# A long convolution and a mixture of experts: split-precision matmuls replaced by plain float32 matmuls

## The diff under test

All splitting is removed: the float16 and float32r copies, the scales, the class that splits weights. Weights, transposed inputs and hidden values stay float32, and each matmul is issued once in float32. The shared expert's weights are loaded at the start of attention on the queue that then loads the inputs; the routed experts' weights are loaded at the start of the shared stage from ScalarE's queue. Memory of the weights is the same size (two float16 parts before, one float32 now). GpSimd keeps its additions in attention.

```diff
+class Weights:
+    def __init__(self, nc, ctx, s, n, tag):
+        sb = lambda m, sh: ctx.enter_context(nc.sbuf_tensor(tag + m, sh, F32))
+        self.gu = sb("gu", [P, n, s["LB"], 2 * s["F"]])
+        self.down = sb("down", [P, n, s["FB"], s["L"]])
...
+    def load(self, eng, e, gate, up, down):
+        F, FB, whole = self.F, self.FB, (self.FB - 1) * P
+        for k, w in enumerate((gate, up)):
+            eng.dma_start(self.gu[:, e, :, k * F:(k + 1) * F], w.rearrange("(c p) f -> p c f", p=P)).then_inc(self.loaded, 16)
+        eng.dma_start(self.down[:, e, 0:FB - 1, :], down[0:whole, :].rearrange("(c p) l -> p c l", p=P)).then_inc(self.loaded, 16)
+        eng.dma_start(self.down[0:self.last, e, FB - 1, :], down[whole:F, :]).then_inc(self.loaded, 16)
...
         @block.sync
         def _(sp):
+            load_shared(sp)
             sp.dma_start(gate_sb[:, :, :], gate_w.rearrange("(a p) e -> p a e", p=P)).then_inc(gate_loaded, 16)
...
-                for part, dst in enumerate((toep_hi, toep_lo)):
-                    src = bass.AP(kpad, (part * H + 2 * pair + u) * (P + L) + 1, [[1, P], [1, L]])
-                    sp.dma_start(dst[:, u, :].bitcast(F32), src).then_inc(toep_loaded[u], 16)
+                src = bass.AP(kpad, (2 * pair + u) * (P + L) + 1, [[1, P], [1, L]])
+                sp.dma_start(toep[:, u, :], src).then_inc(toep_loaded[u], 16)
...
-                pool.tensor_tensor(kv_lo[:, u, :, :], kv[:, u, :, :], kv_hi[:, u, :, :].bitcast(F32), ALU.subtract)\
-                    .then_inc(kv_lo_done, 1)
...
-                    pe.wait_ge(toep_loaded[u], 32 * pair + 32)
-                    pe.wait_ge(kv_lo_done, h + 1 + 2)
+                    pe.wait_ge(toep_loaded[u], 16 * pair + 16)
+                    pe.wait_ge(kv_done, h + 1 + 2)
...
-                                for k, (w, m) in enumerate(((toep_hi, kv_hi), (toep_hi, kv_lo), (toep_lo, kv_hi))):
-                                    mm = pe.matmul(out, w[:, u, t], m[:, u, r, :].rearrange("p b n -> p (b n)"),
-                                                   start=(ib == 0 and k == 0), stop=(ib == lb and k == 2))
+                                mm = pe.matmul(out, toep[:, u, t], kv[:, u, r, :].rearrange("p b n -> p (b n)"),
+                                               start=(ib == 0), stop=(ib == lb))
...
-                act.activation(kv_hi[:, u, :, :], kv[:, u, :, :], ACT.Copy).then_inc(kv_hi_done, 1)
...
                 for kb in range(LB):
-                    for n, (a, b) in enumerate(((0, gu_hi), (0, gu_lo), (1, gu_hi))):
-                        mm = pe.matmul(out, xT[:, x_slot(w), a, kb, :],
-                                       b[:, bass.ds(e, 1), kb, k * F:(k + 1) * F].rearrange("p a f -> p (a f)"),
-                                       start=(kb == 0 and n == 0), stop=(kb == LB - 1 and n == 2))
+                    mm = pe.matmul(out, xT[:, x_slot(w), kb, :],
+                                   gu[:, bass.ds(e, 1), kb, k * F:(k + 1) * F].rearrange("p a f -> p (a f)"),
+                                   start=(kb == 0), stop=(kb == LB - 1))
...
-                for part in range(2):
-                    for fb in range(FB):
-                        n = P if fb < FB - 1 else LAST
-                        mm = pe.transpose(ps_h[0:n, part, fb, :], h16[:, u, part, fb * P:fb * P + n], ident16[:, :])
+                for fb in range(FB):
+                    n = P if fb < FB - 1 else LAST
+                    mm = pe.transpose(ps_h[0:n, fb, :], hid[:, u, fb * P:fb * P + n], ident[:, :])
...
-                    for k, (a, b) in enumerate(((0, down_hi), (0, down_lo), (1, down_hi))):
-                        mm = pe.matmul(ps_y[:, u, :], hT[0:n, u, a, fb, :],
-                                       b[0:n, bass.ds(e, 1), fb, :].rearrange("p a f -> p (a f)"),
-                                       start=(fb == 0 and k == 0), stop=(fb == FB - 1 and k == 2))
+                    mm = pe.matmul(ps_y[:, u, :], hT[0:n, u, fb, :],
+                                   w_down[0:n, bass.ds(e, 1), fb, :].rearrange("p a f -> p (a f)"),
+                                   start=(fb == 0), stop=(fb == FB - 1))
...
+            if not last:
+                pe.wait_ge(weights.loaded, weights.EACH * (s["E"] if routed else 2))
...
+            if shared:
+                load_routed(act)
             act.sem_inc(hT_done, 2)
...
-                dve.scalar_tensor_tensor(hid[:, u, :], ps_gu[u][:, 1, 0:F],
-                                         scales[:, bass.ds(e, 1), 1:2].rearrange("p a k -> p (a k)"),
-                                         gated[:, u, :], ALU.mult, ALU.mult).then_inc(hid_done, 1)
-                dve.wait_ge(hid_done, n + 2)
-                dve.tensor_reduce(hpeak[:, u, :], hid[:, u, :], AX.X, ALU.max, apply_absolute_value=True).then_inc(small, 1)
...
+                dve.wait_ge(h_turned, n)
+                dve.tensor_tensor(hid[:, u, :], ps_gu[u][:, 1, 0:F], gated[:, u, :], ALU.mult).then_inc(hid_done, 1)
```

More of the change, by code:

```diff
@@ L48, in _ @@
                                base=0, pattern=[[-1, P]], channel_multiplier=1).then_inc(drawn, 1)
[L50 to L54, removed]
     s["passed"] = ctx.enter_context(nc.semaphore("waits_passed"))
-    return ident, ident16
+    return ident
 def pass_waits(eng, s):
@@ L86, in run_skewed @@
         outside(step)
[L91 to L186, removed]
@@ new lines @@
+class Weights:
[3 more added lines that the diff above has]
+        self.down = sb("down", [P, n, s["FB"], s["L"]])
+        self.loaded = ctx.enter_context(nc.semaphore(tag + "w_loaded"))
+        self.F, self.FB, self.last = s["F"], s["FB"], s["F"] - (s["FB"] - 1) * P
+    EACH = 64
+    def load(self, eng, e, gate, up, down):
[4 more added lines that the diff above has]
+        eng.dma_start(self.down[0:self.last, e, FB - 1, :], down[whole:F, :]).then_inc(self.loaded, 16)
@@ L194, in pad_kernels @@
         kp = c.enter_context(nc.sbuf_tensor("kp", [H, P + L], F32))
-        parts = c.enter_context(nc.sbuf_tensor("kp_parts", [H, 2, P + L], F32R))
         dcol = c.enter_context(nc.sbuf_tensor("dcol", [H, 1], F32))
-        loaded, zeroed, added, high_done, low_done, stored = (
-            c.enter_context(nc.semaphore(f"kp_{n}")) for n in ("loaded", "zeroed", "added", "high", "low", "stored"))
+        loaded, zeroed, added, stored = (
+            c.enter_context(nc.semaphore(f"kp_{n}")) for n in ("loaded", "zeroed", "added", "stored"))
         block = c.enter_context(nc.Block())
@@ L204, in _ @@
             sp.dma_start(dcol[:, :], dvec.rearrange("(h a) -> h a", a=1)).then_inc(loaded, 16)
-            sp.wait_ge(low_done, 1)
-            sp.dma_start(kpad[:, :, :].rearrange("a h l -> h a l"), parts[:, :, :].bitcast(F32)).then_inc(stored, 16)
+            sp.wait_ge(zeroed, 1)
+            sp.wait_ge(added, 1)
+            sp.dma_start(kpad[:, :], kp[:, :]).then_inc(stored, 16)
             sp.wait_ge(stored, 16)
@@ L406, in attention @@
         c_rev_done, c_turned, q_turned, kext_done, qext_done = (sem(n) for n in ("c_rev", "c_turned", "q_turned", "kext", "qext"))
-        kv_done, kv_hi_done, kv_lo_done = (sem(n) for n in ("kv", "kv_hi", "kv_lo"))
+        kv_done = sem("kv")
         y_done, prods_done, halved, halves_done, summed = (sem(n) for n in ("y", "prods", "halved", "halves", "summed"))
-        x2_done, xn_done, xn_turned, xnT_done, xT_lo_done = (sem(n) for n in ("x2", "xn", "xn_turned", "xnT", "xT_lo"))
+        x2_done, xn_done, xn_turned, xnT_done = (sem(n) for n in ("x2", "xn", "xn_turned", "xnT"))
         logits_done, logits_kept = sem("logits"), sem("logits_kept")
@@ L412, in attention @@
         block = c.enter_context(nc.Block())
[L417 to L421, removed]
-            n = PIECES.get(2 * turn + k - (what in ("reduce", "scale", "high", "low")))
-            return None if n is None else divmod(n, 3)
-        split = SplitPieces(nc, c, s, *shared_w, piece_at, "a_w_")
-        beside = lambda eng, work: (None, lambda turn, k: work(eng, turn, k))
         def rows_of(a, pair, u):
@@ L471, in store_xT @@
             def store_xT(pair, u):
-                sp.wait_ge(xT_lo_done, no(pair, u) + 2)
+                sp.wait_ge(xnT_done, no(pair, u) + 2)
                 pass_waits(sp, s)
-                sp.dma_start(xT_dram[bass.ds((2 * pair + u) * P, P), :], xT[:, u, :, :].rearrange("p a t -> p (a t)"))\
+                sp.dma_start(xT_dram[bass.ds((2 * pair + u) * P, P), :], xnT[:, u, :])\
                   .then_inc(xT_stored[u], 16)
@@ L540, in add_halves @@
                 return stage
-            run_skewed(pool, H, [beside(pool, split.load), beside(pool, split.reduce),
-                                 (1, rstd_of(0, q_moments, q_eps, q_rstd)),
-                                 (5, rstd_of(1, n_moments, n_eps, n_rstd)), (1, low), (2, add_halves((0, 1))),
+            run_skewed(pool, H, [(1, rstd_of(0, q_moments, q_eps, q_rstd)),
```

(117 more changed lines are left out.)

64 lines of the change are left out of this document (8 added, 56 removed).

## The program it belongs to

```python
# x, ctx: (16, 256, 512); H = 32 heads of 8 channels; L = 512
q = layernorm(x); k = v = ctx                       # reshaped to (B, H, 8, L)
kv = einsum('bhil,bhjl->bijhl', k, v)
y = causal_convolution(kv, ssm_kernel) + kv * D      # by FFT in the reference
x = x + einsum('bijhl,bhil->bjhl', y, q)
n = layernorm(x)                                    # 4096 tokens of 512
comb = top2(softmax(n @ gate_w))                    # E = 8
g = silu(n @ w_gate[e]) * (n @ w_up[e])             # 512 -> 352, each expert
routed = sum_e comb[:, e] * (g[e] @ w_down[e])      # 352 -> 512
shared = silu(n @ sw_gate) * (n @ sw_up) @ sw_down  # 512 -> 704 -> 512
x = x + routed + shared
```

## Where the time went without the edit

| | |
|---|---|
| median of 3 runs | 1597.46 us (1595.13 to 1600.4) |
| the profiled execution's own span | 1600.7 us |
| TensorE busy | 1349.1 us (84%) |
| VectorE busy | 1063.9 us (66%) |
| GpSimd busy | 666.3 us (42%) |
| ScalarE busy | 561.9 us (35%) |
| convolution, three passes (L598) | 3 x 640 instructions of 128x288, mean 340, 327, 326 ns |
| GpSimd's subtraction for the low part (L518) | x32, mean 5135 ns |
| granted TensorE clock over the span | 0.929 of full |

### Profiler output for the unedited kernel

How to read it: one execution, slowest core, us unless ns; L and a number is a source line. 1 busy time by engine, 2 the same in 40 slices (tenths; PEclk the granted TensorE clock), 3 DMA queues, 4 the chain that set the end, 5 groups by cost and what they waited for, 6 DMA issues and landing times. The chain is left out here.

```text
span 1600.7 us, 31862 instructions
## 1 busy us (share of the span) xinstructions
PE 1349.1 (84%) x9052; PEld 1004.4 (63%) x9053; DVE 1063.9 (66%) x2140; ACT 561.9 (35%) x989; POOL 666.3 (42%) x566
## 2 busy tenths in 40 slices
PE   1666788898888894379999998799999999997897
PEld 1666788898888894245555554466666666664454
DVE  2887899899999894566776666344444444443687
ACT  2122233333333321133343343244444444443222
POOL 3766699889999992123333332000000000000563
PEclk9787899899998997589999999899999999999899
DMA  4233456556565552445555655222222222222997
GB/s 142 84 116 85 120 151 168 140 159 169 139 165 155 156 138 91 141 151 193 192 192 194 192 195 173 67 84 87 79 85 85 79 87 84 79 88 74 304 319 246
DMA packets 110212, 225.78 MB, mean 141 GB/s; under 512 B 13664, under 2 KB 13664, under 8 KB 110176
## 3 DMA queue, kind: packets, MB, share of 16 engines
q1 hardware_dynamic: 94016, 170.16, 35.6%
q0 software_dynamic: 16160, 55.19, 10.2%
HBM read 130.76 MB, written 94.54 MB: 141 GB/s over the span
## 5 line engine op out<-in xcount | busy, mean ns | idle before, releaser
L598 PE MATMUL a_ps_y<-a_kv_hi,a_toep_hi 128*128 128x288 f32 x640 | 217.4, 340 | 102.1 <-DVE a_prods L794 52.9
L994 POOL DMA_INDIRECT l_g<-y_sorted,slots x64 | 64.3, 1005 | 526.8 <-POOLq L823 485.8
L1015 PE MATMUL e_ps_gu<-gu_hi,e_xT 128*128 x1152 | 282.3, 314 | 0.0
L598 PE MATMUL a_ps_y<-a_kv_lo,a_toep_hi 128*128 128x288 f32 x640 | 209.5, 327 | 0.0
L598 PEld LDWEIGHTS a_ps_y<-a_kv_hi,a_toep_hi 128*128 128x128 f32 x640 | 140.8, 220 | 109.5 <-issue 97.3
L598 PE MATMUL a_ps_y<-a_kv_hi,a_toep_lo 128*128 128x288 f32 x640 | 209.0, 326 | 0.0
L1015 PE MATMUL s_ps_gu<-shared_gu_hi,s_xT 128*128 128x352 f16 x768 | 190.5, 317 | 11.0 <-DMA s_xT<-xT_rows 11.0
L532 POOL TENSOR_TENSOR a_halves<-a_prods 128x512 f32<-128x512 f32 x128 | 185.7, 1464 | 11.3 <-DVE a_prods L794 9.9
L1015 PE MATMUL e_ps_gu<-gu_lo,e_xT 128*128 x576 | 180.6, 314 | 0.0
L518 POOL TENSOR_TENSOR a_kv_lo<-a_kv,a_kv_hi 128x2304 fp32r<-128x2304 f32 x32 | 164.3, 5135 | 22.0 <-ACT a_kv_hi L660 20.5
L1122 DVE SCALAR_TENSOR_TENSOR e_hid<-e_ps_gu,scales,e_gated 128x352 f32<-128x352 f32 x72 | 42.1, 584 | 172.2 <-PE e_ps_gu L1015 172.2
(11 more groups left out here) (182 smaller groups left out, 2744.6 us busy)
## 6 DMA issues: line engine op xcount, KB each, us to landing
x_sorted<-a_zero SPq DMA_DIRECT2D x72, 256.0 KB, 5.8
e_x<-x_sorted SPq DMA_DIRECT2D x72, 256.0 KB, 2.7
y_sorted<-e_y SPq DMA_DIRECT2D x72, 256.0 KB, 2.0
a_c_in<-in_ctx SPq DMA_DIRECT2D x32, 256.0 KB, 6.7
a_x_in<-in_x SPq DMA_DIRECT2D x32, 256.0 KB, 6.5
a_toep_hi<-kpad SPq DMA_DIRECT2D x32, 256.0 KB, 5.4
a_toep_lo<-kpad SPq DMA_DIRECT2D x32, 256.0 KB, 7.0
a_x_again<-in_x SPq DMA_DIRECT2D x32, 256.0 KB, 3.5
```

The lines of the kernel that those rows point to most:

```text
L598: mm = pe.matmul(out, w[:, u, t], m[:, u, r, :].rearrange("p b n -> p (b n)"), start=(ib == 0 and k == 0), stop=(ib == lb and k == 2))
L994: pool.indirect_dma_start(out=g[:, m % SL, k, :], out_offset=None, in_=y_dram[:, :], in_offset=bass.IndirectOffsetOnAxis(ap=slots[:, k, t: ...
L1015: mm = pe.matmul(out, xT[:, x_slot(w), a, kb, :], b[:, bass.ds(e, 1), kb, k * F:(k + 1) * F].rearrange("p a f -> p (a f)"), start=(kb == 0 ...
```

## A guess before measuring

TensorE was taken to bound the kernel where the change acts, four passes replacing three. Routed 130, shared 55, last tiles 25 and attention 10 sum to 220 us: 1815 us, 1745 to 1880 in 8 of 10 cases; slower 95%.

## Measured

The kernel now needs 5.7% more time.

The kernel with the change takes 1688.97 us (median of 4 runs, 1686.55 to 1691.13) beside 1598.93 us before in the same rounds: ratio 1.0566, 95% interval 1.0543 to 1.0589. It is 90 us slower. Slower was forecast; the time of 1815 us and the range from 1745 us up were not reached.

The account below looks back on a forecast made before the run.

Parts of the forecast that it names:

- a plain float32 matmul costs four passes: From the router's matmuls: two instructions of two passes each, four in all; 0.59 us at 352 columns, 0.86 for the down product.
- The rival of one pass an instruction: Router's plain float32 held back by weight loads, really two passes for three; time falls to about 1400 us; faster given 4%.
- the routed stage: Routed experts' 72 tiles: gate and up products plus 1.1 us, down product plus 0.6, say 1.8 us a tile, 130 us.
- the shared stage: Shared expert's 48 half tiles: same terms as routed, less some waits for split pieces, with a late start: plus 55 us.
- waits for the split pieces: Shared expert's 48 half tiles: some of these waits are lost; counted within the plus 55 us.
- a late start behind the weight loads: Shared expert's half tiles: late start behind the burst of weight loads, counted within the plus 55 us.
- the last stage: The last 16 tiles, after the routed ones: plus 25 us.
- attention: TensorE from 13.7 to about 16.3 us a head against 15.7; shorter start, shared weights' load ahead of first inputs: plus 10.
- The period of a head: Attention: a head's period before the change taken as 15.7 us, with TensorE, VectorE and GpSimd all near full.
- TensorE's time per head: Attention: 60 convolution passes become 80, about 8 us into 10.5, so TensorE goes from 13.7 to about 16.3 us.
- The forecast's cost for the shared weights' load ahead of the first inputs: Start of attention: this load stands ahead of the first inputs; counted within attention's plus 10 us, no separate size.

## Review

### Why the prediction was wrong in size, and where it was right

The forecast was slower, 1815 us; measured were 1689 us, 90 us slower than before. **The main cause of the measured time: plain float32 costs TensorE four passes for three, and the three expert stages take 219 us more; attention gives 133 us back. With six all-reduces of the weight splitting replaced by copies and all else kept, attention was 69 us shorter: they had stopped GpSimd, and attention behind it. With the convolution alone in plain float32 it was 61 us shorter.**

**Right: a plain float32 matmul costs four passes.** It was worked out from the router's matmuls as two instructions of two passes, 0.59 us at 352 columns. Measured were 0.296 us an instruction, 0.59 us a matmul, where one float16 pass costs 0.15 us and three cost 0.45. The Trainium skill's page "FP8 and Floating Point Precision", section "TensorE Precision Notes", lists four passes for true float32; the traces agree. The rival of one pass an instruction is out.

**Right: the routed stage.** Forecast 1.8 us a tile, 130 us; measured 8.04 against 6.28 us a tile on average, and 126.5 us. (The forecast writes 0.6 us for the down product; its own terms give 0.7, and its sum of 1.8 holds.) TensorE was idle for 9 us of the stage before and 7 after, so the passes alone set the time.

**Too small: the shared stage.** Forecast +55, measured +81. TensorE's busy time rose by 77.8 us (295.7 to 373.5). The forecast took off some 31 us for waits for the split pieces, and the 34 us of waits for the low part of the hidden values did go; but a new wait of 39.7 us took their place, which the forecast named (a late start behind the weight loads) and gave no price of its own. The 17 MB of routed weights are asked for at once and move at about 345 GB/s, ScalarE issues them until 589 us, and its first activation stands behind them. Issued by GpSimd instead, the stall was 33.9 us and the time 1682 us: there GpSimd's scatters stood behind the loads, and SyncE, which waited for a scatter, issued the stage's next inputs late. Another issuer was not tried.

**Too large: the last stage.** Forecast +25, measured +11.4. TensorE's busy time did rise by 22.8 us (102.2 to 125.0), but its idle time fell from 19.8 to 8.4 us: part of the dearer passes filled waits that were there, among them those for inputs (16.7 to 8.1 us).

**The step that failed: attention.** It was taken as TensorE going from 13.7 to 16.3 us a head against a period of 15.7, with a shorter start and a later first input, so 10 us more; measured were 133 us less. Three things were wrong with it.

- *The weight splitting in attention was put at nothing, without a reason.* The forecast spoke there of GpSimd's subtraction and ScalarE's copy for the convolution's parts, not of the weight pieces. With plain experts alone and the convolution's three passes kept, attention ended 90 us earlier; with all splitting kept and only the all-reduces replaced by copies, 69 us earlier. An all-reduce takes 0.37 us, but GpSimd stands still 6 to 12 us before and about 7 us after it, 85 us over the six (7.5 us of such waits, for VectorE's peaks, remain with copies), and 7 us once at the start of the kernel. VectorE waits for the result in order, 31 us over the six, GpSimd's own additions and the low part of kv come late, and heads 1 to 10 took 187 us before, 147 without all-reduces and 119 with the whole change. TensorE's granted clock over these heads was 0.82 before, 0.93 without all-reduces and 1.00 after: after a wait of 9.82 us, up to 132.8 us, its passes came 0.24 us apart until 137.2 us, then 0.13. Two configuration instructions stand in GpSimd's queue for each all-reduce. The Trainium skill's page "GPSIMD Engine Reference", section "2.1 Instruction dispatch", tells of a code load of about 6 us at the first call of a freshly loaded kernel, with no visible instruction; the trace agrees with it in length for the gap ahead (5.8 to 7.1 us in the first five), and shows a second one of about 7 us behind, at every piece. That these gaps are code loads is not shown by a run; that they come with the all-reduce is.
- *The period of a head was wrong.* The forecast took 15.7 us from the busy times and counts of one window. The distance of two heads, read directly, was 16.76 us in the steady stretch. TensorE was not its bound: it waited up to 2.9 us a head for the low Toeplitz rows, whose load stood behind stores on the queue. With plain experts and the three passes kept, loading these rows ahead of the stores brought the heads from 16.37 to 15.52 us apart; there VectorE (157 of 160 us) and GpSimd (153) were nearly full.
- *TensorE's time per head was too large.* The convolution measured 9.8 us a head, not 10.5 (the three float32r passes had cost 7.9: 60 instructions 0.13 us apart), and the rest 5.3 us, so 15.03 us and not 16.3, at the full clock and without a gap. Plain passes are dearer for TensorE but need no parts, no second Toeplitz load and less VectorE and GpSimd; the convolution alone in plain float32 gave 1535.6 us, 63 us *faster* than before.

Taken one at a time, the all-reduces gave 69 us and the plain convolution 61 us, of the 133 us of the change; they were not taken out together, so that the two add up is not shown. All weight splitting taken out alone gave 90 us, and the plain convolution after it 43 more, so the two gains overlap by 18 us; this was not divided further.

The forecast's cost for the shared weights' load ahead of the first inputs was real, though the first head starts at 25.3 us against 24.7. With the three passes kept, it starts at 17.7 us with neither all-reduces nor that load, and at 29.3 us with the load: about 12 us. Two savings hide it in the whole change: GpSimd's 7 us at the start, and about 4 us for the parts of the Toeplitz rows (29.3 to 25.3 us).

How the time would have gone with the routed loads spread over the shared stage was not tried.

### What to carry to other kernels

Price a change in precision by stage: where TensorE alone is full (the routed experts), four passes for three cost just that; where helper engines make the parts (attention), dropping the parts can pay for the dearer passes, and the fastest kernel measured here with the reference's full computation is the mix, plain in attention and split in the experts (1535.6 us). Before an engine's load is judged by busy time, look for the idle time around its rare instructions: six of 0.37 us cost 69 us here. Before many loads are issued in one go, see what else stands behind them in that queue. Read a pipeline's period from two starts of the same instruction, not from counts.

### What the runs showed of the hardware that was not expected

- An all-reduce over partitions on GpSimd, set among ordinary instructions, came with two standstills of about 6 and 7 us beside its own 0.37 us, and kernels that hold such all-reduces stood still for 7 us more at their start; with six of them replaced by copies attention was 69 us shorter.
- A plain float32 matmul is two instructions, 0.243 us each at 288 columns (12 in 3.08 us, the last alone 0.41), 0.296 at 352, 0.43 at 512; float32r took 0.13 us at 288 columns.
- 32 loads issued in one go kept ScalarE's queue from 538 to 589 us, while GpSimd's queue had issued the same loads by 561 us; TensorE was held for 34 to 40 us either way, with the DMA engines nearly full at 300 to 360 GB/s. On SyncE's queue the stage's inputs still landed within 8.1 and 10.5 us; on GpSimd's queue, behind the loads, scatters took up to 37.2 us.
